# Graph layer with a mixture-of-experts layer behind it: the loop term of each graph made by VectorE inside its sum instead of by ScalarE

## Chip, cores and metric

The kernel runs on one core of one Trainium2 chip. The metric is the device time of one execution in microseconds (us), the median of the runs; lower is better.

## What is computed

`x` holds 128 graphs of 128 nodes with 128 features. A graph layer and then a layer of eight experts are added to it. What matters here is the graph layer; `sigmoid(in_gate)`, `sigmoid(out_gate)` and `sigmoid(lp_gate)` are one number per node:

```python
def _L0_gnn_ref(label, adj_in, adj_out, edge_bias, gate_weight, bias_gate, out_edge_bias, out_gate_weight, out_bias_gate, loop_gate):
    h = label
    origin = jax.lax.stop_gradient(jnp.where(adj_in <= 0, adj_in, 1.0))
    h_in = jnp.einsum('mn,bnd->bmd', origin * adj_in, h)
    in_gate = jnp.einsum('bnd,do->bno', h, gate_weight) + bias_gate
    msg_in = (h_in + edge_bias) * jax.nn.sigmoid(in_gate)
    h_out = jnp.einsum('mn,bnd->bmd', origin.T * adj_out, h)
    out_gate = jnp.einsum('bnd,do->bno', h, out_gate_weight) + out_bias_gate
    msg_out = (h_out + out_edge_bias) * jax.nn.sigmoid(out_gate)
    lp_gate = jnp.einsum('bnd,do->bno', h, loop_gate)
    msg_loop = h * jax.nn.sigmoid(lp_gate)
    return jax.nn.relu(msg_in + msg_out + msg_loop)
...
    x = x + _L0_gnn_ref(_layernorm(x, axis=-1), adj, adj, ...)
    x = x + _L0_ffn_ref(_layernorm(x, axis=-1), ...)
```

## The kernel before

**Two stages.** The graph stage reads the graphs in 16 chunks of 8, normalizes them (`hs`), makes the three messages and their sum, adds it to `x`, normalizes again, finds the two best experts of every node and scatters each node's row into a table sorted by expert. The expert stage then runs 140 units of 256 rows (two passes of 70) through their experts' two layers and scatters the results, on TensorE above all. It starts when the counts of all chunks are known.

**Turns.** In the graph stage every engine runs a written-out list of turns; in turn t it works on several chunks at once, each in another step (`t.back(2)` is the chunk two turns older). Engines wait for each other through semaphores that are raised once per chunk or per half chunk of four graphs; `wait_turn` is such a wait. A tile is one graph's 128 nodes by 128 features. The order within each engine's list is written by hand, there is no scheduler.

**One chunk's way through the parts that the change touches:**

- ScalarE makes `hs` (`norm1`, L687), the sigmoids `sig` (`gates`, L661), and from the inner product in PSUM the first message `t_in` (`times_in`, L671): a copy with a scale per node, one instruction per graph.
- ScalarE makes the loop terms `t_loop` (`loop_terms`, L678) in the same way from `hs`, four before and four after the second normalization (`norm2`, L696).
- VectorE's `times_out` (L883) reads the outer product from PSUM, multiplies it by the second sigmoid and adds `t_in`: one scalar_tensor_tensor per graph, out to `t_sum`. Graphs 0 to 3 follow the statistics at a turn's start, 4 to 7 are spread over its end.
- VectorE's `add_loop` (L894) adds `t_loop` to `t_sum`, four graphs in one tensor_tensor of 512 elements, twice a turn: once in the middle behind the eight `find` (L898), once as the turn's last instruction behind the gate scaling (L1018).
- VectorE's x1 instruction (L859) takes the maximum of `t_sum` and 0 and adds `xs`, for the whole chunk.
- TensorE's `product` (L1277 to L1279) fills the banks of the inner and the outer products, two halves each, when `times_in` and `times_out` have read them.

The rest of VectorE's turn is the two normalizations' statistics (L844) and the small chain from variance to `rstd` and `shift` (L910 to L1009), the logits (L917), their two best (L926, L898) and the counts (L959 to L1004). ScalarE also copies the turned rows for the logits (L706) and makes the row weights (L711, L712). GpSimd splits the experts' weights into a high and a low part at the start (L603) and scatters rows, eight a chunk (L591). The masks of the adjacency matrix (L791 to L800) are made once at the start, the experts' plan (L1121 to L1199) once after the last chunk.

Sizes: `G` = 8 graphs a chunk, `P` = 128; `sig[:, slot, 0..2, b]` is graph b's gate for the inner, the outer and the loop message, one column of SBUF.

Of the kernel before, what the change touches and what calls it, by code (L numbers as in the profile page):

```python
# [10 lines left out]
ALU = mybir.AluOpType  # L11
# [74 lines left out]
def program(nc, x, x_turned, adj, edges, gate_weights, gate_biases, Wg, bg, W1, W2, biases, out):  # L86
# [52 lines left out]
    with ExitStack() as ctx:  # L139
# [181 lines left out]
        s_prod = sem("products_in_psum")  # L321
        s_oread = sem("outer_products_read")
        s_sig = sem("sigmoids_ready")
        s_tin = sem("t_in_ready")
        s_tout = sem("t_out_added")
        s_loop = sem("loop_terms_ready")
        s_x1 = sem("x1_ready")
# [316 lines left out]
        def _(act):  # L644
# [19 lines left out]
            def times_in(t, halves):  # L664
                if t.real:
                    wait_turn(act, s_sig, 1, t, 1)
                    for k in halves:
                        wait_turn(act, s_pin, 2, t, k + 1)
                        wait_turn(act, s_oread, 2, t, k - 1)
                        for b in range(4 * k, 4 * k + 4):  # L670
                            last = act.activation(t_in[:, b, :], ps_in[:, k, b % 4, :], ACT.Copy, scale=sig[:, t.slot(2), 0, b:b + 1])  # L671
                        last.then_inc(s_tin, 1)

            def loop_terms(t, k):
                if t.real:
                    wait_turn(act, s_tout, 2, t, k - 1)
                    for b in range(4 * k, 4 * k + 4):
                        last = act.activation(t_loop[:, b, :], hs[:, t.slot(2), b, :], ACT.Copy, scale=sig[:, t.slot(2), 2, b:b + 1])  # L678
                    last.then_inc(s_loop, 1)

# [33 lines left out]
            def turn(t):  # L714
                norm1(t.back(1), t)
                gates(t.back(1))
                times_in(t.back(2), [1])
                loop_terms(t.back(2), 0)
                norm2(t.back(4), t)
                loop_terms(t.back(2), 1)  # L720
                times_in(t.back(1), [0])
# [56 lines left out]
        def _(dve):  # L778
# [54 lines left out]
            def turn(t, before_):  # L833
# [41 lines left out]
                def times_out(b):  # L875
                    if mid.real:
                        if b % 4 == 0:
                            wait_turn(dve, s_prod, 2, mid, b // 4 + 1)
                            wait_turn(dve, s_tin, 2, mid, b // 4 + 1)
                        if two.real and b == 0:  # L880

                            wait_turn(dve, s_x1, 1, two, 1)
                        ins = dve.scalar_tensor_tensor(out=t_sum[:, b, :], in0=ps_out[:, b // 4, b % 4, :],  # L883
                                                       scalar=sig[:, mid.slot(2), 1, b:b + 1], in1=t_in[:, b, :],
                                                       op0=ALU.mult, op1=ALU.add)
                        if b % 4 == 3:
                            ins.then_inc(s_oread, 1)

                def add_loop(k):
                    if mid.real:  # L890
                        wait_turn(dve, s_oread, 2, mid, 1 + k)
                        wait_turn(dve, s_loop, 2, mid, 1 + k)
                        half = slice(4 * k, 4 * k + 4)
                        dve.tensor_tensor(t_sum[:, half, :], t_sum[:, half, :], t_loop[:, half, :], ALU.add).then_inc(s_tout, 1)  # L894

# [8 lines left out]
                i0, i1 = top_at[:, :, 0], top_at[:, :, 1]  # L904
                at = 0
                for b in range(4):
                    times_out(b)
# [43 lines left out]
                found = own(find(7)) if rt_.real else 0  # L951
                add_loop(0)
                if norms:
# [66 lines left out]

                until = own.n
                add_loop(1)
                return until

# [232 lines left out]
        def _(pe):  # L1257
# [26 lines left out]
            def outer(t, k):  # L1284
                product(t, k, ps_out, adj_out, 1, s_oread, s_prod)

# [198 lines left out]
```

## Time and profile before

| | us |
|---|---|
| median of 3 runs | 741.27 (738.35 to 742.54) |
| the profiled execution, its time | 740.76 |
| its span, first to last instruction | 737.4 |
| busy: TensorE | 658.3 (89% of the span) |
| busy: VectorE | 617.4 (84%) |
| busy: ScalarE | 525.6 (71%) |
| busy: GpSimd | 502.2 (68%) |
| mean granted TensorE clock | 0.956 of 2.4 GHz |

The time of an execution is its span and 3.4 us around it. Shares over the whole span mix the two stages, so the rows below are read by stretch. A start in a timeline counts from the span's start. In a timeline an instruction's row can begin before the one ahead of it has ended: what an instruction costs its engine is the distance to the next start. A row with a count has its first start and the time to its last end.

### The profile page before, as it was taken

What the parts mean: (1) busy time and instruction counts of PE and PEld (TensorE: products, weight loads), DVE (VectorE), ACT (ScalarE), POOL (GpSimd) and SP (SyncE); (2) the same over time, 40 slices, a digit from 0 to 9 for tenths busy, and PEclk for the clock granted to TensorE, in tenths of its full rate; (3) what the DMA queues carried; (4) which work ended last, traced back from release to release, by engine and by line L of the source; (5) the groups of instructions that cost most, each with busy time, mean ns of one, the idle gap of its engine ahead of it and who ended that gap; (6) DMA issues with size and microseconds to landing.
All of it is one profiled execution on the core that took longest, in us unless ns stands there. A gap on an engine that the chain in (4) does not pass through costs nothing. (4 is left out here: it accounts for less than half of the span.)

```text
span 737.4 us, 17201 instructions
## 1 busy us (share of the span) xinstructions
PE 658.3 (89%) x4878; PEld 600.4 (81%) x4878; DVE 617.4 (84%) x2056; ACT 525.6 (71%) x1470; POOL 502.2 (68%) x469
## 2 busy tenths in 40 slices
PE   5978888888963789999999999999999999999990
PEld 4656666666653789999998999988999999999990
DVE  4799999999897578887887888877888888888881
ACT  4689999999961566766776676766676776767760
POOL 2642777677667767776776777766677777777773
PEclk9999999999855799999999999999999999999996
DMA  8999996558222667698388654399754434444110
GB/s 287 334 351 281 351 278 223 201 154 315 95 80 103 196 196 268 218 370 297 131 281 313 210 168 139 113 348 338 252 167 127 127 101 137 121 128 127 44 40 28
DMA packets 63940, 148.21 MB, mean 201 GB/s; under 512 B 14151, under 2 KB 18256, under 8 KB 63840
## 3 DMA queue, kind: packets, MB, share of 16 engines
q1 hardware_dynamic: 44480, 100.15, 43.9%
q0 software_dynamic: 18496, 46.70, 17.7%
q8 instruction: 40, 0.66, 0.4%
q14 instruction: 60, 0.49, 0.2%
q10 hardware_dynamic: 864, 0.21, 0.1%
HBM read 92.15 MB, written 57.27 MB: 203 GB/s over the span
## 5 line engine op out<-in xcount | busy, mean ns | idle before, releaser
L637 POOL DMA_INDIRECT rows<-row,to_row x140 | 169.9, 1213 | 67.1 <-issue 54.5
L634 POOL DMA_INDIRECT out_dram<-row,to_row x140 | 167.5, 1196 | 64.8 <-issue 55.2
L591 POOL DMA_INDIRECT rows<-row,slot_low x128 | 135.2, 1056 | 64.5 <-issue 35.4
L1228 DVE TENSOR_TENSOR act_lo<-act_f,act_hi 128x1024 fp32r<-128x1024 f32 x140 | 171.6, 1226 | 4.8
L746 ACT ACTIVATE in_hi<-bank 128x256 fp32r<-128x256 f32 x140 | 53.9, 385 | 150.9 <-PE bank L1377 150.9
L1223 DVE CAST act_hi<-act_f 128x1024 fp32r<-128x1024 f32 x140 | 98.2, 701 | 69.3 <-ACT act_f L756 69.3
L756 ACT ACTIVATE act_f<-bank,w_t 128x256 f32<-128x256 f32 x376 | 147.8, 476 | 7.0 <-PE bank L1393 5.4
L1391 PE MATMUL bank<-in_hi,w_t 128*128 128x256 f32 x376 | 114.4, 304 | 1.7 <-SPq L501 1.1
L1393 PE MATMUL bank<-in_hi,w_t 128*128 128x256 f32 x376 | 106.3, 283 | 0.0
L1392 PE MATMUL bank<-in_lo,w_t 128*128 128x256 f32 x376 | 106.1, 282 | 0.0
L1403 PE MATMUL bank<-act_hi,w_t 128*128 128x256 f32 x376 | 100.9, 302 | 0.2 <-SPq L501 0.2
L1404 PE MATMUL bank<-act_hi,w_t 128*128 128x256 f32 x376 | 93.1, 281 | 0.0
L1239 DVE SCALAR_TENSOR_TENSOR row<-bank,row 128x128 f32<-128x128 f32 x280 | 83.7, 338 | 0.0
L1391 PEld LDWEIGHTS bank<-in_hi,w_t 128*128 128x128 f32 x376 | 71.9, 191 | 2.7 <-SPq L501 1.4
L756 ACT ACTIVATE act_f<-bank,w_up 128x256 f32<-128x256 f32 x184 | 72.3, 476 | 2.5 <-PE bank L1393 1.4
L1392 PEld LDWEIGHTS bank<-in_lo,w_t 128*128 128x128 f32 x376 | 72.1, 192 | 0.0
L1393 PEld LDWEIGHTS bank<-in_hi,w_t 128*128 128x128 f32 x376 | 71.9, 191 | 0.0
L1403 PEld LDWEIGHTS bank<-act_hi,w_t 128*128 128x128 f32 x376 | 70.9, 189 | 0.5 <-SPq L501 0.4
L1404 PEld LDWEIGHTS bank<-act_hi,w_t 128*128 128x128 f32 x376 | 71.3, 190 | 0.0
L1377 PE MATMUL bank<-ident,row 128*128 128x128 f32 x280 | 55.0, 278 | 10.9 <-DMA row<-rows 10.9
L1218 DVE TENSOR_TENSOR in_lo<-bank,in_hi 128x256 fp32r<-128x256 f32 x140 | 57.4, 410 | 6.1 <-ACT in_hi L746 6.1
L1408 PE MATMUL bank<-act_lo,w_t 128*128 128x256 f32 x376 | 60.2, 282 | 0.0
(227 smaller groups left out, 1694.4 us busy)
## 6 DMA issues: line engine op xcount, KB each, us to landing
row<-rows SPq DMA_DIRECT2D x140, 260.0 KB, 3.4
w_t<-w_split SPq DMA_DIRECT2D x38, 514.0 KB, 6.2
w_up<-w_split SPq DMA_DIRECT2D x18, 514.0 KB, 6.6
xs<-in_x_dram SPq DMA_DIRECT2D x16, 512.0 KB, 5.9
x_t<-in_x_turned_dram SPq DMA_DIRECT2D x16, 512.0 KB, 6.5
rows<-ends_rep SPq DMA_DIRECT2D x15, 260.0 KB, 10.5
rows<-row,to_row POOLq DMA_INDIRECT x140, 3.6
out_dram<-row,to_row POOLq DMA_INDIRECT x140, 2.7
```

Source lines behind the costliest of these rows:

```text
L591: pool.indirect_dma_start(out=rows, out_offset=bass.IndirectOffsetOnAxis(ap=slot_low[:, r, b:b + 1], axis=0), in_=row[:, r, b, :], in_offs ...
L634: pool.indirect_dma_start(out=out_rows, out_offset=at, in_=got[:, g, j, P:2 * P], in_offset=None, bounds_check=TOKENS - 1, oob_is_err=Fals ...
L637: pool.indirect_dma_start(out=rows, out_offset=at, in_=got[:, g, j, :], in_offset=None, bounds_check=NROWS - 1, oob_is_err=False).then_inc ...
L756: last = act.activation(act_f[:, s, c, :], ps_h(t, half)[:, i, :], ACT.Gelu, bias=bias[:, c:c + 1])
L1223: dve.tensor_copy(act_hi[:, t.slot(LATE + 1)], act_f[:, t.slot(2)]).then_inc(s_hhi, 1)
L1228: dve.tensor_tensor(act_lo[:, s], act_f[:, t.slot(2)], act_hi[:, s].bitcast(F32), ALU.subtract).then_inc(s_hlo, 1)
L1239: last = dve.scalar_tensor_tensor(out=got[:, g, j, P:2 * P], in0=ps_o(t)[:, j, :], scalar=w, in1=got[:, g, j, P:2 * P], op0=ALU.mult, op1= ...
L1391: pe.matmul(dst, hi, in_hi[:, s], start=True, stop=False)
L1392: pe.matmul(dst, hi, in_lo[:, s], start=False, stop=False)
L1393: last = pe.matmul(dst, lo, in_hi[:, s], start=False, stop=True)
L1403: pe.matmul(ps_y(t), hi, act_hi[:, s, c, :], start=(c == 0), stop=False)
L1404: pe.matmul(ps_y(t), lo, act_hi[:, s, c, :], start=False, stop=False)
```

## The change

`t_loop` keeps its place but is now a partial sum. VectorE's `add_loop` makes `hs` times the loop gate plus `t_in`, one scalar_tensor_tensor per graph, ahead of `times_out`, which then adds the outer message to that. ScalarE's `loop_terms` goes. With it the semaphores change their meaning: `t_in` is free when the loop terms are added (`s_loop`), the outer product's bank when `times_out` has read it (`s_tout`, which takes over from `s_oread`).

```diff
@@ -666,17 +665,10 @@
                     for k in halves:
                         wait_turn(act, s_pin, 2, t, k + 1)
-                        wait_turn(act, s_oread, 2, t, k - 1)
+                        wait_turn(act, s_loop, 2, t, k - 1)
                         for b in range(4 * k, 4 * k + 4):
...
-            def loop_terms(t, k):
-                if t.real:
-                    wait_turn(act, s_tout, 2, t, k - 1)
-                    for b in range(4 * k, 4 * k + 4):
-                        last = act.activation(t_loop[:, b, :], hs[:, t.slot(2), b, :], ACT.Copy, scale=sig[:, t.slot(2), 2, b:b + 1])
-                    last.then_inc(s_loop, 1)
...
                 times_in(t.back(2), [1])
-                loop_terms(t.back(2), 0)
                 norm2(t.back(4), t)
-                loop_terms(t.back(2), 1)
                 times_in(t.back(1), [0])
@@ -876,22 +866,26 @@
                             wait_turn(dve, s_prod, 2, mid, b // 4 + 1)
-                            wait_turn(dve, s_tin, 2, mid, b // 4 + 1)
+                            wait_turn(dve, s_loop, 2, mid, b // 4 + 1)
...
                         ins = dve.scalar_tensor_tensor(out=t_sum[:, b, :], in0=ps_out[:, b // 4, b % 4, :],
-                                                       scalar=sig[:, mid.slot(2), 1, b:b + 1], in1=t_in[:, b, :],
+                                                       scalar=sig[:, mid.slot(2), 1, b:b + 1], in1=t_loop[:, b, :],
                                                        op0=ALU.mult, op1=ALU.add)
                         if b % 4 == 3:
-                            ins.then_inc(s_oread, 1)
+                            ins.then_inc(s_tout, 1)
 
                 def add_loop(k):
                     if mid.real:
-                        wait_turn(dve, s_oread, 2, mid, 1 + k)
-                        wait_turn(dve, s_loop, 2, mid, 1 + k)
-                        half = slice(4 * k, 4 * k + 4)
-                        dve.tensor_tensor(t_sum[:, half, :], t_sum[:, half, :], t_loop[:, half, :], ALU.add).then_inc(s_tout, 1)
+
+                        wait_turn(dve, s_tout, 2, mid, k - 1)
+                        wait_turn(dve, s_tin, 2, mid, 1 + k)
+                        for b in range(4 * k, 4 * k + 4):
+                            ins = dve.scalar_tensor_tensor(out=t_loop[:, b, :], in0=hs[:, mid.slot(2), b, :],
+                                                           scalar=sig[:, mid.slot(2), 2, b:b + 1], in1=t_in[:, b, :],
+                                                           op0=ALU.mult, op1=ALU.add)
+                        ins.then_inc(s_loop, 1)
...
                 at = 0
+                add_loop(0)
                 for b in range(4):
                     times_out(b)
...
                 found = own(find(7)) if rt_.real else 0
-                add_loop(0)
+                add_loop(1)
...
-                until = own.n
-                add_loop(1)
-                return until
+                return own.n
@@ -1282,7 +1275,7 @@
             def outer(t, k):
-                product(t, k, ps_out, adj_out, 1, s_oread, s_prod)
+                product(t, k, ps_out, adj_out, 1, s_tout, s_prod)
```

**Order on VectorE, from the end of the statistics to the first small step of a turn.** Before (`t_sum<-bank,sig,t_in` is times_out, `ln_tmp<-stats` the variance):

```order
L830 TENSOR_REDUCE slot_low<-ranked 128x8 [waits ranks_read]
L831 TENSOR_REDUCE row<-ranked 128x8
L883 SCALAR_TENSOR_TENSOR t_sum<-bank,sig,t_in 128x128 [waits x1_ready,t_in_ready,products_in_psum]
L883 SCALAR_TENSOR_TENSOR t_sum<-bank,sig,t_in 128x128 x3
L910 TENSOR_SCALAR ln_tmp<-stats 128x16 [waits dve_own]
L917 TENSOR_TENSOR logit<-bank,bg_s 128x64 [waits logits_in_psum]
```

With the change:

```order
L820 TENSOR_REDUCE slot_low<-ranked 128x8 [waits ranks_read]
L821 TENSOR_REDUCE row<-ranked 128x8
L885 SCALAR_TENSOR_TENSOR t_loop<-hs,sig,t_in 128x128 [waits t_in_ready,outer_products_added]
L885 SCALAR_TENSOR_TENSOR t_loop<-hs,sig,t_in 128x128 x3
L873 SCALAR_TENSOR_TENSOR t_sum<-bank,sig,t_loop 128x128 [waits x1_ready,loop_terms_added,products_in_psum]
L873 SCALAR_TENSOR_TENSOR t_sum<-bank,sig,t_loop 128x128 x3
L905 TENSOR_SCALAR ln_tmp<-stats 128x16 [waits dve_own]
```

Four loop instructions stand ahead of the four of times_out, whose first now waits for them.

**Order on VectorE, from the end of a turn into the next.** Before (`gate<-bank,rstd` is the gate scaling, `row<-t_sum,xs` the x1 instruction):

```order
L883 SCALAR_TENSOR_TENSOR t_sum<-bank,sig,t_in 128x128
L1018 TENSOR_TENSOR gate<-bank,rstd 128x24 [waits sigmoids_ready,gates_in_psum]
L894 TENSOR_TENSOR t_sum<-t_sum,t_loop 128x512 [waits loop_terms_ready,outer_products_read]
L844 BN_STATS stats<-xs 128x6 [waits x_loaded0,norms_ready,dve_own]
L844 BN_STATS stats<-xs 128x6
L859 SCALAR_TENSOR_TENSOR row<-t_sum,xs 128x8x128 [waits t_out_added,row_scattered0]
```

With the change:

```order
L873 SCALAR_TENSOR_TENSOR t_sum<-bank,sig,t_loop 128x128
L1013 TENSOR_TENSOR gate<-bank,rstd 128x24 [waits sigmoids_ready,gates_in_psum]
L834 BN_STATS stats<-xs 128x6 [waits x_loaded3,norms_ready,dve_own]
L834 BN_STATS stats<-xs 128x6
L849 SCALAR_TENSOR_TENSOR row<-t_sum,xs 128x8x128 [waits outer_products_added]
```

The add at the turn's end is gone, and the x1 instruction waits for times_out alone (the waits on scattered rows differ because the rows are of another chunk). The other add of a turn, in the middle behind the eight `find`, has become four loop instructions in the same place.

**Order on ScalarE, between the sigmoids and the copies of turned rows.** Before (`t_in<-bank,sig` is times_in, `row<-row,shift,rstd` the second normalization):

```order
L671 ACTIVATE t_in<-bank,sig 128x128 [waits outer_products_read,inner_products_in_psum,sigmoids_ready]
L671 ACTIVATE t_in<-bank,sig 128x128 x3
L678 ACTIVATE t_loop<-hs,sig 128x128 [waits t_out_added]
L678 ACTIVATE t_loop<-hs,sig 128x128 x3
L696 ACTIVATE row<-row,shift,rstd 128x128 [waits norms_ready]
L696 ACTIVATE row<-row,shift,rstd 128x128 x7
L678 ACTIVATE t_loop<-hs,sig 128x128 [waits t_out_added]
L678 ACTIVATE t_loop<-hs,sig 128x128 x3
L671 ACTIVATE t_in<-bank,sig 128x128 [waits outer_products_read,inner_products_in_psum,sigmoids_ready]
L671 ACTIVATE t_in<-bank,sig 128x128 x3
```

With the change:

```order
L670 ACTIVATE t_in<-bank,sig 128x128 [waits loop_terms_added,inner_products_in_psum,sigmoids_ready]
L670 ACTIVATE t_in<-bank,sig 128x128 x3
L688 ACTIVATE row<-row,shift,rstd 128x128 [waits norms_ready]
L688 ACTIVATE row<-row,shift,rstd 128x128 x7
L670 ACTIVATE t_in<-bank,sig 128x128 [waits loop_terms_added,inner_products_in_psum,sigmoids_ready]
L670 ACTIVATE t_in<-bank,sig 128x128 x3
L698 ACTIVATE h2T<-bank 128x512 [waits h2T_in_psum,logits_in_psum]
```

The eight loop terms are gone; times_in waits for VectorE's loop instructions where it waited for times_out.

## Rows read from the trace of the kernel before

**Rows 1.** The page, busy tenths in 40 equal slices of the span.
```profile
PE   5978888888963789999999999999999999999990
DVE  4799999999897578887887888877888888888881
ACT  4689999999961566766776676766676776767760
```

**Rows 2.** Five stretches from 60 to 180 us: their sum, busy us by engine.
```profile
sum 120.00, PE 104.32 PEld 75.04 DVE 118.29 ACT 119.92 POOL 77.92; mean PE 20.86 PEld 15.01 DVE 23.66 ACT 23.98 POOL 15.58
```

**Rows 3.** Timeline of VectorE: start us, us, engine, line, operation, count.
```profile
122.00 0.67 DVE L894 TENSOR_TENSOR t_sum<-t_sum,t_loop 128x512 f32<-128x512 f32 x1
122.58 0.19 DVE L955 SCALAR_TENSOR_TENSOR ln_tmp<-ln_tmp 128x16 f32<-128x16 f32 x1
...
125.01 0.34 DVE L883 SCALAR_TENSOR_TENSOR t_sum<-bank,sig,t_in 128x128 f32<-128x128 f32 x1
...
125.38 0.69 DVE L894 TENSOR_TENSOR t_sum<-t_sum,t_loop 128x512 f32<-128x512 f32 x1
125.99 0.76 DVE L844 BATCH_NORM_STATS2 stats<-xs 128x6 f32<-128x256 f32 x2
...
130.43 1.11 DVE L883 SCALAR_TENSOR_TENSOR t_sum<-bank,sig,t_in 128x128 f32<-128x128 f32 x4
131.46 0.16 DVE L910 TENSOR_SCALAR ln_tmp<-stats 128x16 f32<-128x16 f32 x1
...
181.61 0.67 DVE L894 TENSOR_TENSOR t_sum<-t_sum,t_loop 128x512 f32<-128x512 f32 x1
```

**Rows 4.** Timeline of ScalarE, the loop terms of the second half, five turns apart.
```profile
123.12 1.28 ACT L678 ACTIVATE t_loop<-hs,sig 128x128 f32<-128x128 f32 x4
...
183.78 1.43 ACT L678 ACTIVATE t_loop<-hs,sig 128x128 f32<-128x128 f32 x4
```

**Rows 5.** Waits of VectorE from 12 to 212 us: us in total, times, longest.
```profile
DVE gate L1018 <- PE bank L1307: 6.7, 2, 5.6
DVE logit L917 <- PE bank L1318: 2.1, 1, 2.1
DVE row L859 <- DMA rows<-row,slot_low: 1.4, 2, 0.7
DVE rstd L998 <- ACT row L696: 0.5, 2, 0.3
```

**Rows 6.** Timeline of VectorE at the start, the masks.
```profile
7.96 0.28 DVE L791 SCALAR_TENSOR_TENSOR tmp_m<-adj_s 128x128 f32<-128x128 f32 x1
8.16 0.29 DVE L792 SCALAR_TENSOR_TENSOR tmp_m<-adj_t 128x128 f32<-128x128 f32 x1
```

**Rows 7.** Timeline of VectorE after 187 us and in the planning after 231 us.
```profile
187.37 0.29 DVE L822 TENSOR_TENSOR ranked<-bank,hot 128x128 f32<-128x128 f32 x1
187.58 1.41 DVE L844 BATCH_NORM_STATS2 stats<-row 128x6 f32<-128x256 f32 x4
...
231.81 0.15 DVE L1140 TENSOR_SCALAR blank_units<-cls 128x1 f32<-128x1 f32 x1
...
232.08 0.23 DVE L1145 TENSOR_SCALAR node_to<-node_f,last_unit 128x3 f32<-128x3 f32 x1
```

**Rows 8.** Timeline of VectorE and of GpSimd while GpSimd splits the weights.
```profile
44.81 1.11 DVE L883 SCALAR_TENSOR_TENSOR t_sum<-bank,sig,t_in 128x128 f32<-128x128 f32 x4
45.83 2.75 DVE L910 TENSOR_SCALAR ln_tmp<-stats 128x16 f32<-128x16 f32 x1
...
53.18 2.30 DVE L859 SCALAR_TENSOR_TENSOR row<-t_sum,xs 128x1024 f32<-128x1024 f32 x1
46.04 2.51 POOL L603 TENSOR_TENSOR act_f<-act_f,w_t 128x512 fp32r<-128x512 f32 x2
```

**Rows 9.** Two stretches of TensorE: busy us (count), granted clock, DMA share, GB/s.
```profile
40.00:50.00 10.00, 6.94 (x32) 1.00 1.07 333
...
184.00:186.00 2.00, 1.90 (x7) 0.74 0.22 77
```

More of the change, by code:

```diff
@@ L321, in program @@
         s_prod = sem("products_in_psum")
-        s_oread = sem("outer_products_read")
         s_sig = sem("sigmoids_ready")
         s_tin = sem("t_in_ready")
-        s_tout = sem("t_out_added")
-        s_loop = sem("loop_terms_ready")
+        s_tout = sem("outer_products_added")
+        s_loop = sem("loop_terms_added")
         s_x1 = sem("x1_ready")
```

## The prediction, made before the changed kernel ran

> **What bounds the kernel now.** In the rows VectorE is DVE, ScalarE is ACT, TensorE is PE and GpSimd is POOL. I read the page's slices first [rows 1]. One slice is 18.4 us. To about 205 us VectorE and ScalarE are both at 9 tenths or more; that is the graph stage, in which the change lies. From about 250 us to the end TensorE is at 9 and the other two below it; that is the expert stage, which the change does not touch and which starts when the graph stage has placed its last rows. What the graph stage loses or gains should therefore go to the end one to one.
>
> The busy times inside the graph stage come next [rows 2]: in 120 us ScalarE is busy 119.92 and VectorE 118.29, so neither has room. The reader is to see that "relieve ScalarE" is worth something here only as far as VectorE does not have to pay for it.
>
> Then the timeline of VectorE [rows 3], which gives the length of a turn: the first add of a turn (L894) starts at 122.00 and, five turns on, at 181.61, so a turn is 59.61 / 5 = 11.92 us. The same on ScalarE, with the loop terms of the second half, which start at 123.12 and 183.78 [rows 4]: 12.13 us. ScalarE is thus slower by 0.21 us a turn and falls behind; the waits of VectorE [rows 5] show where that is paid: once, 2.1 us before L917, near the end of the stage, and 0.5 us before L998. Over the whole stage VectorE hardly waits: its turns consist of its own work.
>
> **The change, part by part.**
>
> *Removed from ScalarE:* eight loop terms a turn, in two groups of four of 1.28 us [rows 4], 2.56 us in all. Its turn falls from 12.13 to about 9.6 us. By itself that gives back no more than what VectorE waits for it.
>
> *Removed from VectorE:* two adds of 512 elements a turn. Each holds the engine until the next start: 122.58 - 122.00 = 0.58 us and 125.99 - 125.38 = 0.61 us [rows 3], together 1.19 us.
>
> *Added to VectorE:* eight scalar_tensor_tensor of 128 elements a turn, with a scalar from a column of `sig` and both tensors in SBUF. Before, no instruction has this exact form; the nearest is times_out (L883): same operation and size, scalar from the same tile, one tensor from SBUF and one from PSUM. Four of these hold the engine for 131.46 - 130.43 = 1.03 us, 0.257 each [rows 3]. The other near form has both tensors in SBUF and a constant for the scalar: the masks L791 and L792 stand 0.20 us apart [rows 6]. The question is whether the 0.057 us between them belongs to the PSUM tensor or to the scalar from memory. Two rows decide. L822 reads PSUM, has no scalar, and holds the engine for 187.58 - 187.37 = 0.21 us for the same 128 elements, as if from SBUF. And L1145, all in SBUF with a scalar from memory, takes 0.23 us for 3 elements, where L1140, with constants, takes 0.15 for one [rows 7]. The scalar costs it, and the new instruction has one. I take 0.257; 0.20 stays as the lower bound.
>
> Here the Trainium skill speaks otherwise: its page "VectorE: DVE Perf Modes", section "The TRN2 errata", gives a VectorE instruction 58 cycles plus its elements when the source is in SBUF and 120 when it is in PSUM, which as an estimate is 0.19 us against 0.26 here. By that rule the eight would cost 1.55 us and the turn would grow by about half of what I say. L822's 0.21 us speaks against it; it is the first rival.
>
> *The new wait inside VectorE:* times_out(0) now waits for the fourth loop instruction just ahead of it, through `loop_terms_added`, where before it followed an unrelated reduction. Four in a row last 1.11 us from first start to last end, and a start behind a finished predecessor comes about 0.03 us later (L883 at 125.01 lasts 0.34, to 125.35; the add that needs it starts at 125.38 [rows 3]). So the first half costs 1.14 and the second 1.03 us, 2.17 together. Behind this wait on VectorE's queue stand the sums and the whole routing; who waits for them is TensorE, for times_out(3), to refill its bank. That comes 1.14 us later in each turn, and its result is wanted a turn later.
>
> *Moved:* add_loop stands ahead of times_out instead of behind it, and `t_in` is freed by add_loop. ScalarE's times_in waits for that, long done. The x1 instruction (L859) now waits for times_out(7), with the gate and two statistics in between: nothing. No DMA is added, and neither SP's nor GpSimd's queue is passed.
>
> *Per turn:* 2.17 - 1.19 = +0.98 us, 16 turns have such sums: +15.7 us.
>
> *What a later VectorE absorbs* [rows 5]: in the first of the 16 turns the engine already waits over 1 us for TensorE before L1018 (6.7 us in two waits, of which the longer, 5.6, comes ahead of the first sums), so that this turn's 0.98 is covered. The 2.1 us before L917 and the 0.5 before L998 are ScalarE's lateness and go with the loop terms. The 1.4 us before L859 are scatters that GpSimd has not landed; VectorE comes some 5 us later by then. Together 5.0 us. What is late next: nothing that I find; ScalarE has 3 us of room in a turn of 12.9, GpSimd's eight scatters already fit, and TensorE is the engine to watch (below).
>
> *GpSimd's weight splitting, to about 59 us.* In that time VectorE's L910 takes 2.75 us instead of 0.16 [rows 3, 8] and ends with GpSimd's L603, and L859, with two tensors in SBUF, takes 2.30 for 1024 elements [rows 8], where two adds of 512, also from SBUF, hold the engine for 1.19 later on. The new instructions have two tensors in SBUF and will wait in the same way. The Trainium skill says that too ("GPSIMD Engine Reference", section "Key points": GpSimd shares SBUF interfaces with VectorE, and an instruction with two SBUF inputs contends); the trace agrees with the 2.30 us. But L910 stands behind them and waited until the same moment anyway. New is only that times_out, which ran beside the splitting, now comes after it: 1.03 us in at most three turns, 0 to +3.1 us. I take 0, since the later start of each turn also lets some of the splitting finish, and keep 3.1 for the range.
>
> *Sum:* 15.7 - 5.0 = +10.7 us. The profiled execution took 740.76 us, so 751.5; it lies 0.5 us below the median of the runs, 741.27. **I predict 752.0 us.**
>
> **The rivals.**
>
> 1. *SBUF sources are cheap.* At 0.20 us each the first half costs 3 x 0.20 + 0.28 + 0.03 = 0.91 and the second 0.80 us: +0.52 a turn, 8.3 in all, less 5.0: +3.3, **744.5 us**. For it: the masks [rows 6]. Against it: L822 and L1145 [rows 7].
> 2. *TensorE's clock falls in the stage.* With a turn of 12.9 us TensorE waits longer for VectorE. It does fall once now: in the stretch from 184 us the granted clock is 0.74, on the way from 2.4 to 1.2 GHz [rows 9], after a time of waiting for ScalarE, and the 2.1 us before L917 follow. If this came in every second turn, it would cost some 8 x 2.1 = 17 us more: **769 us**. Against it: from 40 to 50 us TensorE is busy 6.94 of 10 us, less than the 81% that I expect (10.4 us of work, from 104.32 in ten turns [rows 2], in 12.9), and the clock stays at 1.00 [rows 9].
> 3. *Faster: ScalarE paces the stage, and VectorE's busy time hides waits for it.* The place is VectorE's turn of 11.92 us. ScalarE has no idle time and loses 2.56 us. If more than 0.98 us of VectorE's turn were such hidden waiting, the stage would shorten; with 2 us hidden, by 16 x 1.02 = 16 us, **725 us**. Against it: four times_out take 1.11 us at 44.81 us [rows 8], where ScalarE is not yet loaded with the routing work, and the same 1.11 at 130.43 [rows 3]. The engine's rows look like work.
>
> **How the numbers follow.** The forecast has a chance of 0.72, rival 1 0.11, rival 2 0.11, rival 3 0.06. A measurement of this kernel can tell a difference of about 0.5%, 3.7 us. The forecast and rival 2 are slower than that, and of rival 1 the part above 745: 0.72 + 0.11 + 0.04 = 0.87. Within it lies the rest of rival 1 and a weak form of rival 3: 0.08. Faster: 0.05. The range: at the low end the price of rival 1, 744.5. At the high end nothing absorbed and the splitting paid, 740.76 + 15.7 + 3.1 = 759.6, plus the 0.5 to the median: 760. It leaves out rival 3 and most of rival 2, less than 2 in 10.
>
> **What would show it.** Right: the new group has 128 instructions of about 0.34 us each, four of them start to start in 1.03 us; VectorE's turn is 12.9 us with no wait in it; ScalarE has over 2 us of idle time a turn, ended by VectorE; the expert stage keeps its length. Rival 1 would show in a group mean near 0.28, rival 2 in a granted clock below 1.00 between 60 and 180 us and a VectorE that waits for TensorE, rival 3 in a turn below 11.92 us. The forecast is wrong if the turn grows by less than 0.6 or by more than 1.3 us, or if the expert stage changes its length by more than 2 us.

## The result, and the profile after

The changed kernel takes **753.13 us** (median of 10 runs, 748.75 to 756.08) where the kernel before, on the same chip, takes 739.24 (10 runs, 735.52 to 745.63): a ratio of 1.0183, with a 95% interval of 1.0146 to 1.0219. It is slower by 13.9 us. The forecast was 752.0, +10.7 on the kernel before. The direction, the range and most terms held; one term was taken as 0 and came to some 4.5 us. That the time lies only 1.1 us from the forecast is in part luck: the kernel before took 2.0 us less in these ten runs than in the three from which the forecast counts (739.24 against 741.27), and beside it the change costs 3.2 us more than forecast.

The profiled execution took 755.49 us with a span of 753.5 (before 740.76 and 737.4). The slices of its page, VectorE, ScalarE and the granted TensorE clock:

```profile
DVE  4999999999998568887887888887888888888881
ACT  5357868787854256675676766766766776677660
PEclk9788899898965599999999999999999999999996
```

Beside [rows 1] VectorE's row is the same to the eye, and ScalarE's is not: its 9s in the graph stage have become 6s to 8s. The clock shows 7s to 9s there, which is taken up below. Five stretches of 24 us, as in [rows 2], two of them and the sum (busy us by engine with counts, then clock, DMA share and GB/s):

```profile
84.00:108.00 24.00, 22.53 (x105) 16.71 (x105) 23.72 (x139) 18.06 (x57) 14.92 (x16) 0.79 0.99 286
...
156.00:180.00 24.00, 19.15 (x110) 13.94 (x110) 23.91 (x145) 18.73 (x58) 15.53 (x16) 1.00 0.48 153
sum 120.00, PE 108.11 PEld 79.52 DVE 117.95 ACT 96.29 POOL 65.23; mean PE 21.62 PEld 15.90 DVE 23.59 ACT 19.26 POOL 13.05
```

In 120 us, 9.35 turns, ScalarE now has 120 - 96.29 = 23.7 us without work, 2.5 a turn; VectorE has none to speak of. The waits of both engines over the whole graph stage say the same (us in total, times, longest), the first two of each:

```profile
DVE gate L1013 <- PE bank L1300: 5.0, 1, 5.0
DVE logit L912 <- PE bank L1311: 1.1, 1, 1.1
ACT h2T L698 <- PE bank L1260: 25.4, 15, 4.6
ACT hs L679 <- DVE t_sum L873: 18.0, 9, 5.6
```

Of the waits in [rows 5], VectorE's for ScalarE (L998) and for scattered rows (L859) are gone. ScalarE waits for VectorE and for TensorE instead. A turn on VectorE's timeline:

```profile
128.68 1.13 DVE L885 SCALAR_TENSOR_TENSOR t_loop<-hs,sig,t_in 128x128 f32<-128x128 f32 x4
129.90 1.13 DVE L873 SCALAR_TENSOR_TENSOR t_sum<-bank,sig,t_loop 128x128 f32<-128x128 f32 x4
130.95 0.16 DVE L905 TENSOR_SCALAR ln_tmp<-stats 128x16 f32<-128x16 f32 x1
...
133.31 1.12 DVE L885 SCALAR_TENSOR_TENSOR t_loop<-hs,sig,t_in 128x128 f32<-128x128 f32 x4
134.35 0.17 DVE L950 SCALAR_TENSOR_TENSOR ln_tmp<-ln_tmp 128x16 f32<-128x16 f32 x1
...
137.02 0.17 DVE L1013 TENSOR_TENSOR gate<-bank,rstd 128x24 f32<-128x24 f32 x1
...
146.13 1.12 DVE L885 SCALAR_TENSOR_TENSOR t_loop<-hs,sig,t_in 128x128 f32<-128x128 f32 x4
...
149.85 0.17 DVE L1013 TENSOR_TENSOR gate<-bank,rstd 128x24 f32<-128x24 f32 x1
```

A turn lasts 146.13 - 133.31 = 12.82 us (forecast: 12.9). The second half of the loop instructions costs 134.35 - 133.31 = 1.04 us, as forecast (1.03); the first, with times_out waiting for its last one, 129.90 - 128.68 = 1.22 (forecast: 1.14).

**Where the time came in.** The gate scaling is one instruction a turn and stands near its end, so its starts date the turns. Before, one add of 0.61 us [rows 3] still stood behind it in each turn with sums, and the loop instructions that replace it stand ahead of it; a lateness read here is thus, from the first turn with sums on, 0.6 us more than what the turns so far cost, and these 0.6 us come back behind the 16th turn. Before, in the 6th and the 16th turn:

```profile
64.53 0.17 DVE L1018 TENSOR_TENSOR gate<-bank,rstd 128x24 f32<-128x24 f32 x1
...
185.22 0.17 DVE L1018 TENSOR_TENSOR gate<-bank,rstd 128x24 f32<-128x24 f32 x1
```

With the change:

```profile
72.64 0.17 DVE L1013 TENSOR_TENSOR gate<-bank,rstd 128x24 f32<-128x24 f32 x1
...
201.19 0.17 DVE L1013 TENSOR_TENSOR gate<-bank,rstd 128x24 f32<-128x24 f32 x1
```

So the change costs 8.1 us up to the 6th turn, of which only four have sums, and 16.0 - 8.1 = 7.9 in the next ten. The last count starts at 243.63 us, 14.7 later than before (228.93): 1.3 us come back at the end. From there to the end of the span it is 509.9 us against 508.5. The ten full turns cost hardly more than the first four, and that is what the experiments had to explain.

The first of these turns, on VectorE and GpSimd (L602 is the splitting of weights):

```profile
20.67 2.56 POOL L602 TENSOR_TENSOR row<-row,w_up 128x512 fp32r<-128x512 f32 x2 [7.21 <-DMA w_up<-in_W_dram]
21.61 5.08 DVE L885 SCALAR_TENSOR_TENSOR t_loop<-hs,sig,t_in 128x128 f32<-128x128 f32 x4
23.77 2.49 POOL L602 TENSOR_TENSOR row<-row,w_up 128x512 fp32r<-128x512 f32 x2
26.79 1.13 DVE L873 SCALAR_TENSOR_TENSOR t_sum<-bank,sig,t_loop 128x128 f32<-128x128 f32 x4
27.83 0.17 DVE L905 TENSOR_SCALAR ln_tmp<-stats 128x16 f32<-128x16 f32 x1
...
30.63 2.48 POOL L602 TENSOR_TENSOR row<-row,w_up 128x512 fp32r<-128x512 f32 x2 [3.86 <-DMA w_up<-in_W_dram]
30.92 1.00 DVE L993 SCALAR_TENSOR_TENSOR rstd<-ln_tmp 128x16 f32<-128x16 f32 x1
32.11 1.04 DVE L1004 SCALAR_TENSOR_TENSOR shift<-stats,rstd 128x16 f32<-128x16 f32 x1
33.67 2.50 POOL L602 TENSOR_TENSOR row<-row,w_up 128x512 fp32r<-128x512 f32 x2
34.10 3.17 DVE L849 SCALAR_TENSOR_TENSOR row<-t_sum,xs 128x1024 f32<-128x1024 f32 x1
```

The same turn before (L603 is the splitting there):

```profile
19.55 2.50 POOL L603 TENSOR_TENSOR row<-row,w_up 128x512 fp32r<-128x512 f32 x2 [6.24 <-DMA w_up<-in_W_dram]
22.58 2.51 POOL L603 TENSOR_TENSOR row<-row,w_up 128x512 fp32r<-128x512 f32 x2
23.45 1.68 DVE L910 TENSOR_SCALAR ln_tmp<-stats 128x16 f32<-128x16 f32 x1
...
31.24 1.62 DVE L859 SCALAR_TENSOR_TENSOR row<-t_sum,xs 128x1024 f32<-128x1024 f32 x1
```

The reader is to see three things. Four loop instructions, 1.13 us of work, last 5.08 and end just behind GpSimd's second group (23.77 + 2.49 = 26.26). times_out, which reads a bank of PSUM, comes only then, and takes its usual 1.13. And the small instructions and x1 behind it, all with their tensors in SBUF, now fall on the next two groups: 1.00, 1.04 and 3.17 us for instructions that take 0.16, 0.16 and 1.20 in the turn of the gate scaling at 137.02.

### The profile page after: what moved, and what is told of

Same layout as the page of the kernel before. It is cut to its first block and busy times, and to the rows that moved or that the text cites. A ratio compares the mean times of both kernels' runs of the same rounds, so it can differ in the third digit from the quotient of the medians.

```text
span 753.5 us, 17167 instructions
## 1 busy us (share of the span) xinstructions
PE 673.2 (89%) x4878; PEld 614.8 (82%) x4878; DVE 636.0 (84%) x2152; ACT 491.1 (65%) x1342; POOL 496.3 (66%) x469
## 5 line engine op out<-in xcount | busy, mean ns | idle before, releaser
L636 POOL DMA_INDIRECT rows<-row,to_row x140 | 168.0, 1200 | 70.9 <-issue 52.3
L590 POOL DMA_INDIRECT rows<-row,slot_low x128 | 132.9, 1038 | 87.8 <-DVE row L821 51.5
L679 ACT ACTIVATE hs<-xs,shift,rstd 128x128 f32<-128x128 f32 x128 | 51.0, 482 | 19.7 <-DVE t_sum L873 18.0
```

The lines of the kernel that those rows point to most:

```text
L590: pool.indirect_dma_start(out=rows, out_offset=bass.IndirectOffsetOnAxis(ap=slot_low[:, r, b:b + 1], axis=0), in_=row[:, r, b, :], in_offs ...
L636: pool.indirect_dma_start(out=rows, out_offset=at, in_=got[:, g, j, :], in_offset=None, bounds_check=NROWS - 1, oob_is_err=False).then_inc ...
```

## The experiments

My theory after the result: the 16 turns cost what was forecast (VectorE's own work, of which the scalar from memory is a part), and the rest comes from the first turns, where the loop instructions meet GpSimd's splitting. The rivals were the three of the prediction, and that the rest comes from the order of the instructions in the later turns. Every run is compared with the kernel before on its own chip, whose medians in the jobs that follow were 740.57, 738.12 and 737.54 us.

### The price of one instruction: two constants

`const_loop` gives the loop instruction a constant as its scalar:

```diff
                             ins = dve.scalar_tensor_tensor(out=t_loop[:, b, :], in0=hs[:, mid.slot(2), b, :],
-                                                           scalar=sig[:, mid.slot(2), 2, b:b + 1], in1=t_in[:, b, :],
+                                                           scalar=0.5, in1=t_in[:, b, :],
```

> The changed kernel with a constant (0.5) in place of the loop gate's column as the scalar of the eight loop instructions; the loop gate is left out of the result. Theory (a scalar from memory costs VectorE 0.057 us an instruction): the group's mean falls from 341 ns to about 284, a turn from 12.83 us to 12.37, the time by 16 x 0.46 = 7 us to about 746, a ratio near 1.008 to the kernel before. Rival (the scalar's place costs nothing, the longer instruction is that of a tensor in PSUM): mean, turn and time as in the changed kernel, 341 ns, 12.83 us and 753 us.

`const_out` does the same to times_out, which reads PSUM:

```diff
                         ins = dve.scalar_tensor_tensor(out=t_sum[:, b, :], in0=ps_out[:, b // 4, b % 4, :],
-                                                       scalar=sig[:, mid.slot(2), 1, b:b + 1], in1=t_loop[:, b, :],
+                                                       scalar=0.5, in1=t_loop[:, b, :],
```

> The changed kernel with a constant (0.5) in place of the outer gate's column as the scalar of times_out, which reads PSUM; the outer gate is left out of the result. Theory (the scalar from memory costs it, PSUM does not): the mean of times_out falls from 339 ns to about 284, a turn to 12.37 us, the time to about 746. Rival (PSUM costs it): 339 ns, 12.83 us and 753 us as in the changed kernel.

The groups of both instructions from 60 to 180 us (count, busy us, mean ns of one, idle before). The changed kernel:

```profile
L873 DVE SCALAR_TENSOR_TENSOR t_sum<-bank,sig,t_loop 128x128 f32<-128x128 f32 x72 | 22.2, 339 | 0.8
L885 DVE SCALAR_TENSOR_TENSOR t_loop<-hs,sig,t_in 128x128 f32<-128x128 f32 x72 | 20.2, 341 | 0.0
```

`const_loop`:

```profile
L885 DVE SCALAR_TENSOR_TENSOR t_loop<-hs,t_in 128x128 f32<-128x128 f32 x76 | 16.7, 279 | 0.0
```

`const_out`:

```profile
L873 DVE SCALAR_TENSOR_TENSOR t_sum<-bank,t_loop 128x128 f32<-128x128 f32 x78 | 19.2, 278 | 1.0
```

The four means are two pairs: 341 and 339 ns with a scalar from memory, 279 and 278 with a constant, and in neither pair does it matter whether a tensor lies in SBUF or in PSUM. The steady turn is 12.35 us in both runs, 0.48 = 8 x 0.06 less than the changed kernel's, as expected. `const_out` took 743.87 us (ratio 1.0046, 1.0016 to 1.0077), 2 below what was expected; `const_loop` 748.86 (1.0101, 1.0041 to 1.0161), 3 above. In its profile three of the later turns are longer than the rest: one of 15.57 us, in which VectorE waits 3.1 us for `xs` from memory (why it came late is open), and two of 13.12 and 13.82 us, in which it waits 2.0 us for TensorE, whose granted clock was 0.50 from 164 to 172 us (more on this under rival 2 below). The reading rests on the durations and the turn, not on these two times.

By the Trainium skill's page "VectorE: DVE Perf Modes", section "The TRN2 errata", source SBUF should have come out 62 cycles shorter than source PSUM; here the measurement decides, and the two sources cost the same to 2 ns. Rival 1 falls.

### Is ScalarE the pace? Its loop terms away, and put back

`before_no_loop` is the kernel before without ScalarE's loop terms and without the wait for them; its adds stay, and `t_loop`, set to zero once at the start, is what they add:

```diff
-                loop_terms(t.back(2), 0)
                 norm2(t.back(4), t)
-                loop_terms(t.back(2), 1)
...
                         wait_turn(dve, s_oread, 2, mid, 1 + k)
-                        wait_turn(dve, s_loop, 2, mid, 1 + k)
```

> The kernel before with ScalarE's loop terms left out (t_loop stays zero, VectorE still adds it): ScalarE is relieved and VectorE is not charged; the loop term is left out of the result. Theory (VectorE's own work bounds the graph stage): VectorE's turn stays at 11.9 us, only its waits of 2 to 3 us at the stage's end go, 737 to 738 us, ratio 0.996 to 0.998. Rival (ScalarE paces the stage and VectorE's rows hide waits for it): the turn falls below 11.7 us and the time by more than 4 us, below 736, down to 725.

It took 736.19 us: ratio 0.9937 (0.9909 to 0.9966), 4.4 us less by the medians. That is somewhat more than expected, and is all that a ScalarE without any loop term can give. Of the rival's marks it meets the one of 4 us, by 0.4; the other two, a turn below 11.7 us and a time below 736, it does not. Six of its last ten turns last 11.76 to 11.83 us, as long as the kernel before's 7th and 8th (11.79 and 11.83): VectorE's undisturbed turn contains no hidden wait that an idler ScalarE would free. Rival 3 needed 1 to 2 us a turn. (The profiled execution is the longest of the twelve, 742.0 us; its longer turns hold waits for TensorE and for `xs`.)

`scalar_loaded` goes the other way: the changed kernel, with eight copies of the same size on ScalarE in the places of the loop terms, whose results nobody reads:

```diff
+                spare_terms(t.back(2), 0)
                 norm2(t.back(4), t)
+                spare_terms(t.back(2), 1)
```

> The changed kernel with eight copies of the removed form put back on ScalarE, into a tile that nobody reads: VectorE is charged and ScalarE is not relieved. Theory (ScalarE's 12.1 us fit into VectorE's turn of 12.83): the turn and the time stay as in the changed kernel, 752 to 755 us. Rival (ScalarE's relief gave back a part of the cost): longer by 2.5 us or more, 756 us and above.

It took 754.01 us (1.0206, 1.0165 to 1.0248), and most of its later turns last 12.82 or 12.83 us; two of 13.21 and 14.22 hold waits of 1.6 us for TensorE, taken up under rival 2. Putting the work back on ScalarE leaves the turn as it is: what the change took off ScalarE is worth nothing once VectorE is that long.

### The wait inside VectorE

`loop_early` places three small instructions that need nothing of this between the loop instructions and times_out:

```diff
-                place_rows(pl)
...
                 add_loop(0)
+                place_rows(pl)
                 for b in range(4):
                     times_out(b)
```

> The changed kernel with the first four loop instructions of a turn ahead of the three small instructions that place the rows, so that times_out no longer follows them directly. Theory (the wait inside VectorE costs 1.22 - 1.04 = 0.18 us a turn): a turn of 12.65 us and 16 x 0.18 = 2.9 us less than the changed kernel, about 750 us, ratio 1.014. Rival (that time is a part of the instructions wherever they stand): 12.83 us and 753 us.

Its timeline of VectorE:

```profile
154.68 1.12 DVE L884 SCALAR_TENSOR_TENSOR t_loop<-hs,sig,t_in 128x128 f32<-128x128 f32 x4
155.72 0.16 DVE L816 COPY row<-token_of 128x8 int32<-128x8 int32 x1
155.80 0.25 DVE L820 TENSOR_REDUCE slot_low<-ranked 128x8 int32<-128x64 f32 x1
155.97 0.26 DVE L821 TENSOR_REDUCE row<-ranked 128x8 int32<-128x64 f32 x1
156.15 1.11 DVE L872 SCALAR_TENSOR_TENSOR t_sum<-bank,sig,t_loop 128x128 f32<-128x128 f32 x4
```

The loop group now costs 1.04 us instead of 1.22, and the turn 12.63 us (167.32 - 154.68 = 12.64) instead of 12.83. The run took 750.15 us (1.0147, 1.0108 to 1.0186). Waiting for one's own predecessor costs 0.18 us a turn, 3 us in all by this; the prediction had about 0.11 of it. The changed kernel did not run on this chip, so the 3 us rest on the turns and not on two times.

### The weight splitting

`after_no_split` and `before_no_split` cut GpSimd's subtraction to one column, so that the splitting is all but gone in each kernel:

```diff
                 for e in range(2):
-                    last = pool.tensor_tensor(w_raw[k][:, e].bitcast(F32R), w_raw[k][:, e], w_hi[k][:, e].bitcast(F32), ALU.subtract)
+                    last = pool.tensor_tensor(w_raw[k][:, e, 0:1].bitcast(F32R), w_raw[k][:, e, 0:1], w_hi[k][:, e, 0:1].bitcast(F32), ALU.subtract)
```

> The changed kernel with GpSimd's weight splitting cut to one column of each part, so that the weights' low parts are wrong but nothing occupies GpSimd in the first 55 us. Theory (the loop instructions' waits for GpSimd in the first four turns made about 5 us of the change's 14): no loop instruction group lasts over 1.2 us, and the time is 8 to 12 us above the kernel before without splitting. Rival (the steady turns make all of it): 14 us above the kernel before without splitting.

> The kernel before with GpSimd's weight splitting cut to one column of each part, the weights' low parts being wrong, as the partner of the changed kernel without splitting. VectorE loses its waits for GpSimd in L910 and L859, some 6 us, of which TensorE's slow start may take back a part: 733 to 738 us under either theory; what tells them apart is the distance to the partner.

They took 745.46 us (1.0106, 1.0067 to 1.0145) and 737.09 (0.9973, 0.9942 to 1.0005): without the splitting the change costs 8.4 us instead of 13.9, which was measured on another chip. The gate scaling of the 6th turn, `after_no_split` and then `before_no_split`:

```profile
60.87 0.17 DVE L1013 TENSOR_TENSOR gate<-bank,rstd 128x24 f32<-128x24 f32 x1
```

```profile
59.74 0.16 DVE L1018 TENSOR_TENSOR gate<-bank,rstd 128x24 f32<-128x24 f32 x1
```

The lateness at this point is 1.1 us where it was 8.1 with the splitting. That is less than the loop instructions' own price, and for another reason: from its 2nd to its 6th turn `before_no_split` waits 5.9 us for ScalarE, TensorE and `xs`, and `after_no_split` 2.9. The stretch takes 41.49 us in the one and 42.71 in the other; with the 3.0 us of waits added, the change costs 4.2 us there, about its own price (4 x 1.01, and 0.61 by this dating), so that no excess is left. But of the 5.5 us between 13.9 and 8.4 a part is these waits and not the splitting. `before_no_split` shows ScalarE's pace as well: its last seven turns of the ten last 12.1 to 12.2 us each, with this wait on VectorE from 60 to 180 us:

```profile
DVE rstd L998 <- ACT row L696: 1.5, 6, 0.3
```

### Is it the instruction, or its place?

`loop_behind` keeps eight loop instructions on VectorE, in the places of the two adds of the kernel before: behind times_out, added to its result. ScalarE's `loop_terms` goes here too.

```diff
                 def add_loop(k):
                     if mid.real:
                         wait_turn(dve, s_oread, 2, mid, 1 + k)
-                        wait_turn(dve, s_loop, 2, mid, 1 + k)
-                        half = slice(4 * k, 4 * k + 4)
-                        dve.tensor_tensor(t_sum[:, half, :], t_sum[:, half, :], t_loop[:, half, :], ALU.add).then_inc(s_tout, 1)
+                        for b in range(4 * k, 4 * k + 4):
+                            ins = dve.scalar_tensor_tensor(out=t_sum[:, b, :], in0=hs[:, mid.slot(2), b, :],
+                                                           scalar=sig[:, mid.slot(2), 2, b:b + 1], in1=t_sum[:, b, :],
+                                                           op0=ALU.mult, op1=ALU.add)
+                        ins.then_inc(s_tout, 1)
```

> ScalarE makes no loop term here either, and VectorE makes all eight, but in the places where the two adds of the kernel before stood: behind times_out, added to its result, so times_out waits for ScalarE alone as it did before. My theory is that the excess over the price of the instructions in the first turns comes from the order of the change: the loop instructions, which wait through a pair of GpSimd's splitting, stand ahead of times_out and push it and the small chain behind it into GpSimd's next pair. Then here the gate scaling of the sixth turn comes some 4 to 5 us later than in the kernel before (five turns of 0.9), where in the changed kernel it comes 8 us later; the later turns last about 12.7 us, since no instruction follows its own predecessor; in all some 748 us. The rival is that the two SBUF inputs cost the excess wherever the instruction stands: then the sixth turn comes 7 to 8 us later here too, and the time is 751 to 752.

`after_again` is the changed kernel once more, beside it on the same chip:

> The changed kernel itself, on the chip of the run beside it: 752 to 755 us, turns of 12.83 us, and the gate scaling of the sixth turn some 8 us later than in the kernel before if that lateness belongs to the kernel; if it was a chance of one execution, another number between 5 and 10.

`loop_behind` took 748.03 us (1.0143, 1.0107 to 1.0179), `after_again` 755.95 (1.0241, 1.0204 to 1.0277): 7.9 us apart. On this chip the change thus costs 18.4 us, more than the 13.9 of the first comparison. In the profile of `after_again` two of the later turns last 13.3 and 14.2 us; 1.5 us of this is VectorE waiting for TensorE (under rival 2 below), and the rest of the difference between the two chips is open. The first turns of `loop_behind` on VectorE and GpSimd, and its gate scaling of the 6th turn:

```profile
19.82 1.11 DVE L874 SCALAR_TENSOR_TENSOR t_sum<-bank,sig,t_in 128x128 f32<-128x128 f32 x4
20.85 1.28 DVE L903 TENSOR_SCALAR ln_tmp<-stats 128x16 f32<-128x16 f32 x1
...
22.38 2.81 DVE L923 TENSOR_SCALAR ln_bits<-ln_bits 128x16 int32<-128x16 int32 x1
...
25.53 1.13 DVE L884 SCALAR_TENSOR_TENSOR t_sum<-hs,sig,t_sum 128x128 f32<-128x128 f32 x4
...
52.02 2.17 DVE L884 SCALAR_TENSOR_TENSOR t_sum<-hs,sig,t_sum 128x128 f32<-128x128 f32 x4
...
65.36 0.17 DVE L1011 TENSOR_TENSOR gate<-bank,rstd 128x24 f32<-128x24 f32 x1
```

```profile
19.59 2.51 POOL L603 TENSOR_TENSOR row<-row,w_up 128x512 fp32r<-128x512 f32 x2 [6.48 <-DMA w_up<-in_W_dram]
...
22.64 2.51 POOL L603 TENSOR_TENSOR row<-row,w_up 128x512 fp32r<-128x512 f32 x2
```

Here times_out runs beside the splitting, as it did before; two small instructions wait it out (1.28 and 2.81 us), and the loop instructions behind them take 1.13. A later group, at 52.02 us, meets the splitting and takes 2.17, so the place does not free them of it. The 6th turn comes 0.8 us later than before, against 8.1 in the changed kernel and 7.7 in `after_again` (72.20 us); I had expected 4 to 5. Part of that is a 2nd turn that comes early in this profile (18.37 us against 20.98, with a shorter wait for TensorE). Counted from the 2nd turn to the 6th, the kernel before takes 43.55 us, `loop_behind` 46.99, the changed kernel 52.49 and `after_again` 50.97: the four turns cost 3.4 us with the instructions behind times_out, which is about their own price, and 8.9 and 7.4 ahead of it. `scalar_loaded`, whose 2nd turn comes as early as that of `loop_behind` (18.36 us), takes 51.48. The rival, that two SBUF inputs cost the excess wherever the instruction stands, falls as far as one profile of `loop_behind` can show it: the place decides, and how much it costs varies from run to run (below). The later turns last 12.67 us. The time, 748, is the expected one.

No version here that computes everything is faster than the kernel before; `loop_behind` is the best way found of moving the loop terms, and still slower by 1.1 to 1.8%.

## Why the prediction was right, and which term was not

- **What bounds the graph stage: right.** VectorE's own work, with ScalarE close behind in the kernel before: its last three turns up to the 16th, 12.05 to 12.16 us, run at ScalarE's pace, as do the last seven of `before_no_split`. `before_no_loop` and `scalar_loaded` change ScalarE's load by the whole of the loop terms and move the time by 4.4 us down and not measurably up.
- **The price of a turn: right.** +0.98 us forecast; 12.83 us against some 11.82 for an undisturbed turn before gives +1.01. The choice of 0.257 us by the scalar from memory, from L822 and L1145 [rows 7], is what `const_loop` and `const_out` show. The wait for the own predecessor was 0.08 us larger than forecast.
- **What a later VectorE absorbs: right in the ten turns.** They should have lost 9.8 - 1.4 - 0.5 = 7.9 us and lost 7.9. The two turns behind them should have lost 1.96 and won back the 2.11 of L917 and the 0.61 of the dating, 0.76 gained in all; they gained 1.27. The wait at L917 is gone and the 1.6 us of L1069 (L1076 before) are the same in both; where the other 0.5 us are from I have not followed.
- **GpSimd's weight splitting: wrong.** The step that failed reads "L910 stands behind them and waited until the same moment anyway", with 0 us taken and 3.1 as the most. By the prediction's terms the 6th turn should have come 4 x 0.98 - 0.98 = 2.9 us late, 3.5 with the 0.6 of the dating; it came 8.1 late. This excess of 4.6, less the 0.5 gained in the point above, is the 4.0 by which the whole lateness at the last count missed (14.7 against 10.7). Not all that came late by the 6th turn is the splitting:

```profile
66.69 0.22 DVE L912 TENSOR_TENSOR logit<-bank,bg_s 128x64 f32<-128x64 f32 x1 [1.14 <-PE bank L1311]
```

  From the 2nd to the 6th turn the kernel loses 8.94 us; 4.65 are the instructions' own price (4 x 1.01 and the 0.61), 1.14 is this wait for TensorE, and waits of 1.37 us in the kernel before are gone: 8.94 - 4.65 - 1.14 + 1.37 = 4.52 us are left for the splitting. The moment was not the same: the loop instructions lasted until 26.7 us, where L910 ended at 23.45 + 1.68 = 25.1 before, and GpSimd's first group began 1.1 us later (20.67 against 19.55); times_out came behind that; and then a step that I did not look for: the turn, now shifted, put L993, L1004 and x1 on GpSimd's next two groups, where they took 1.00, 1.04 and 3.17 us in place of the 0.17, 0.17 and 1.62 of the same turn before, 3.3 us more. That the splitting makes it is shown by the pair without it, that the order has a part in it by `loop_behind`. How much is the order itself and how much where the next group happens to fall is open: from the 2nd to the 6th turn the four profiles with the loop instructions ahead of times_out, and splitting and scalar left as they are, lose 7.4 to 9.1 us, where the instructions' own price is 3.9 to 4.7. `const_loop` and `const_out` have the same order and lose 4.6 and 4.0, where it is 2.7: with the same order but other moments the excess is 1.3 to 1.9.
- **Rival 2: its event came, and its price came too, but seldom.** The argument for a clock of 1.00 was wrong: the granted clock was 0.79 from 84 to 108 us, a mean between its levels of 1.2 and 2.4 GHz, and 0.86 to 1.00 in the other four stretches, where it was 1.00 in all five before. At 0.79 TensorE was busy 22.53 of 24 us and VectorE did not wait for it. But the 1.14 us at 66.69 above look like such a price: the clock was 0.62 and 0.53 in the two stretches of 4 us from 56 us on, and TensorE had no idle time in them. The two long turns of `after_again` show it again:

```profile
123.97 0.18 DVE L1013 TENSOR_TENSOR gate<-bank,rstd 128x24 f32<-128x24 f32 x1 [0.36 <-PE bank L1300]
...
127.81 0.29 DVE L812 TENSOR_TENSOR ranked<-bank,hot 128x128 f32<-128x128 f32 x1 [1.17 <-PE bank L1288]
```

  There the clock was 0.50, the lower level, from 116 to 124 us, with TensorE busy all the time; from 108 to 112, before it fell, it had been busy 2.92 of 4 us. `scalar_loaded`, `const_loop`, `loop_early` and `before_no_loop` have such a place too behind the 6th turn, where the clock falls to 0.50 and VectorE waits 1.3 to 2.5 us for TensorE; there, as in `after_again`, its turns are 1.4 to 2.7 us longer in all. The 2.1 us that the rival put on a fall was thus near; what did not come is a fall that VectorE waits for in every second turn.
- **The expert stage: right.** 509.9 us from the last count against 508.5.

The Trainium skill's page "SBUF — State Buffer", section "Who interferes with whom", says that a VectorE instruction with two SBUF inputs and a GpSimd instruction that reads SBUF exclude each other, the later one blocked until the other has finished, while one with a single SBUF input outside the two-port modes does not contend. The 5.08 us of the four loop instructions beside the splitting and the 1.11 of times_out in `loop_behind` while GpSimd's group ran (19.82 us in the one timeline, 19.59 to 22.10 in the other) agree with that: the second tensor of times_out is in PSUM. L910 reads one tensor from SBUF and waited too (2.75 us [rows 8]); whether it runs in a two-port mode no run here shows. Read as a rule on order, it asks which instruction stands first at the moment of the meeting, and that is the question that the prediction put to one pair only.

## What to carry to other kernels

Price a moved operation by the engine that takes it, from the nearest instruction with the same kinds of operands: here the column of scalars cost 0.06 us, and where the tensors lay cost nothing, except beside GpSimd's splitting. An engine without idle time gives back only what others wait for it (4.4 us for 16 turns' 2.56), so relieve it only with work that the other engine has room for. Where another engine excludes some instructions for a while, a change of order moves the excluded ones ahead of work that could have run beside it; follow the shifted turn to the next meeting, not only to the first.

## What the runs showed of the hardware

- A scalar_tensor_tensor of 128 x 128 on VectorE takes 278 to 279 ns with a constant and 339 to 341 with a scalar column in SBUF, with SBUF or PSUM sources alike; back to back it holds the engine for 0.20 and 0.26 us.
- Behind its own predecessor's result a VectorE instruction starts 0.18 us later than behind an unrelated one (1.22 against 1.04 us for the group).
- A lower clock of TensorE cost next to nothing where that engine was not waited for (0.79 from 84 to 108 us in the changed kernel), and 1.4 to 2.7 us where the clock fell to 0.50 and VectorE came to wait for it (five profiles, among them `after_again` from 116 to 124 us).
